# Four conditioned transformer blocks: norm factors loaded first, later loads held back, a table loaded in a wait

**Trace summary.** How to read it: one execution, slowest core, us unless ns; L and a number is a source line. 1 busy time by engine, 2 the same in 40 slices (tenths; PEclk the granted TensorE clock), 3 DMA queues, 4 the chain that set the end, 5 groups by cost and what they waited for, 6 DMA issues and landing times.

```text
span 258.8 us, 7826 instructions; the slowest of 8 cores (255.4 to 258.8 us)
## 1 busy us (share of the span) xinstructions
PE 224.5 (87%) x2521; PEld 170.5 (66%) x2521; DVE 147.9 (57%) x442; ACT 122.2 (47%) x304; POOL 28.7 (11%) x72
## 2 busy tenths in 40 slices
PE   7619997967999799989998999899979998998784
PEld 7515584643786478747874787478748875787473
DVE  5233466445775476637663766376567756871541
ACT  3212412575345653664366536653742665356431
POOL 6105001000611000100010001000100010100000
PEclk9956689999999999999999999999997999999999
DMA  6630048125343400000000000000000000000000
GB/s 105 188 129 16 1 114 197 67 47 151 101 66 98 95 0 3 4 0 3 3 5 0 3 0 3 4 1 3 3 1 3 3 3 3 0 3 3 23 4 23
DMA packets 15072, 9.53 MB, mean 37 GB/s; under 512 B 8669, under 2 KB 13362, under 8 KB 15034
## 3 DMA queue, kind: packets, MB, share of 16 engines
q1 hardware_dynamic: 13752, 8.49, 13.2%
q10 hardware_dynamic: 1282, 0.55, 1.1%
HBM read 8.69 MB, written 0.34 MB: 35 GB/s over the span
## 4 chain that ended last, share of the span: by engine, by line
PE 68%; DVE 12%; issue 10%; DMA 4%; ACT 3%; POOL 1%; DVEq 1%; ACTq 1%; POOLq 0%
PE S_bank L1256 8%; PE E_bank L1349 8%; PE E_bank L1335 8%; PE E_bank L1336 6%; PE S_bank L1281 6%; PE E_bank L1218 6%; PE E_bank L1219 5%; PE E_bank L1296 4%; DMA gain<-in_g 4%; PE E_bank L1230 2%; PE E_bank L1321 2%; PE E_bank L1206 2%; PE E_bank L1268 2%; PE E_bank L1322 2%; PE E_bank L1304 2%
## 5 line engine op out<-in xcount | busy, mean ns | idle before, releaser
L935 DVE TENSOR_REDUCE max_pad<-S_bank 128x4 f32<-128x512 f32 x64 | 40.5, 683 | 7.1 <-PE S_bank L1256 6.9
L608 ACT ACTIVATE probs<-S_bank 128x512 f32<-128x512 f32 x64 | 34.4, 611 | 14.5 <-PE S_bank L1281 13.5
L436 POOL TENSOR_TENSOR rstd<-var,neg_half 128x1 f32<-128x1 f32 x32 | 17.6, 549 | 206.9 <-DVE var L841 150.4
L1335 PE MATMUL E_bank<-h2T,w_h 128*128 128x128 f32 (+1 forms) x160 | 33.1, 288 | 0.0
L1336 PE MATMUL E_bank<-h2T_rem,w_h_rem 128*128 128x128 f32 (+1 forms) x160 | 30.9, 275 | 0.0
L641 ACT ACTIVATE gelu<-E_bank 128x512 f32<-128x512 f32 (+1 forms) x32 | 13.0, 431 | 30.2 <-PE E_bank L1336 30.1
L1256 PE MATMUL S_bank<-kT,qT 32*128 32x128 f32 x512 | 25.3, 302 | 0.8
L970 DVE TENSOR_TENSOR gated<-E_bank,gates 128x144 f32<-128x144 f32 x32 | 9.7, 303 | 28.1 <-PE E_bank L1322 21.4
L1335 PEld LDWEIGHTS E_bank<-h2T,w_h 128*128 128x128 f32 (+1 forms) x160 | 22.4, 180 | 3.9 <-issue 1.2
L1256 PEld LDWEIGHTS S_bank<-kT,qT 32*128 32x128 f32 x512 | 21.0, 202 | 5.4 <-issue 4.6
L1349 PE MATMUL E_bank<-w_f,gelu 128*128 128x144 f32 (+1 forms) x160 | 23.4, 293 | 0.7 <-ACT gelu L641 0.6
(11 more groups left out here) (136 smaller groups left out, 337.2 us busy)
## 6 DMA issues: line engine op xcount, KB each, us to landing
gates<-gates_dram SPq DMA_DIRECT2D x4, 576.0 KB, 4.2
w_ada<-in_ada SPq DMA_DIRECT2D x3, 432.0 KB
w_f<-in_f_w SPq DMA_DIRECT2D x4, 288.0 KB
w_h<-in_h_w SPq DMA_DIRECT2D x4, 288.0 KB
w_h<-in_h_w SPq DMA_DIRECT2D x3, 216.0 KB
x<-in_x ACTq DMA_DIRECT2D x2, 144.0 KB, 6.2
w_ada<-in_ada SPq DMA_DIRECT2D x1, 288.0 KB
w_o<-in_o_w SPq DMA_DIRECT2D x4, 72.0 KB
```

The source lines that it names most:

```text
L436: eng.tensor_tensor(rstd[i][:, b:b + 1], var[i][:, b:b + 1], neg_half[:, 0:1], ALU.pow)\
L608: eng.activation(probs[b][:, j, :], S_bank[j][:, :], ACT.Exp, scale=float(HD) ** -0.5)\
L935: eng.tensor_reduce(max_pad[b][:, :].rearrange("p (h r) -> p h r", h=2)[:, :, j * ROWS + MAX_ROW:j * ROWS + MAX_ROW + PAIR], S_bank[j][:, ...
L1335: eng.matmul(o, w_h[l][:, cols], h2T[:, tok], start=True, stop=False)
```

**Old kernel.**

- median of 3 runs: 260.75 us (260.56 to 260.77)
- profiled execution, its own time: 260.3 us
- its span, slowest core: 258.8 us (cores 255.4 to 258.8)
- TensorE matmul busy: 224.5 us (87%)
- VectorE busy: 147.9 us (57%)
- ScalarE busy: 122.2 us (47%)
- GpSimd busy: 28.7 us (11%)
- share of the chain that ended last: PE 68%, DVE 12%, issue 10%, DMA 4%, ACT 3%

**Reference program.**

```python
# x: (32, 128, 144), c: (32, 144); four layers in a row, 16 heads of 9, hidden 576
mod = silu(c) @ ada_w.T + ada_b                 # six vectors of 144 for each sequence
shift_msa, scale_msa, gate_msa, shift_mlp, scale_mlp, gate_mlp = split(mod, 6)
gate_msa, gate_mlp = tanh(gate_msa), tanh(gate_mlp)        # layer 0 only
h = rmsnorm(x, g1) * (1 + scale_msa) + shift_msa           # layers 1-3: layernorm
q, k, v = heads(h @ qkv_w.T + qkv_b)
q, k = rmsnorm(q, qg), rmsnorm(k, kg)                      # layer 0 only
o = softmax(q @ k.T / 3) @ v
x = x + gate_msa * (o @ proj_w.T + proj_b)
h2 = rmsnorm(x, g2) * (1 + scale_mlp) + shift_mlp
x = x + gate_mlp * (gelu(h2 @ fc1_w.T + fc1_b) @ fc2_w.T + fc2_b)
```

**Patch.** The factors g1 and g2 are loaded on SyncE's queue behind the conditioning vector and the first part of the modulation weights. SyncE then waits for the first projection's weights, loads the head factors and goes on with the rest. The clearing of the first weights' remainder rows comes first on VectorE and in two pieces. ScalarE takes the exponentials for silu ahead of clearing its pads, and uses the logarithm once more behind the first group's queries. VectorE takes silu earlier, TensorE the shifts ahead of the first flip of rows. Some stages of later groups change places, and the counts of filling transposes change.

```diff
 # SyncE
             load_c()
             load_ada(0, 0)
+            load_gains()
+
+            eng.wait_ge(setup["w_main0"], 32)
+            load_head_gains()
             load_ada(0, 1)
             load_ada(1)
             load_late(0)
             load_ada(2)
-            eng.wait_ge(setup["first_rows_clear"], 1)
+            eng.wait_ge(setup["first_rows_clear"], 2)
             load_main(0, 1)
 # ScalarE
+            def logs_again():
+
+                eng.activation(table_use[:, 3:4], table_use[:, 0:1], ACT.Ln, bias=1.0).then_inc(setup["log_table"], 1)
...
             load_x((0,))
             load_first_weights()
+            c_exps()
             clear_pads()
-            c_exps()
+            eng.activation(table_use[:, 1:2], table_use[:, 0:1], ACT.Ln, bias=1.0).then_inc(setup["log_table"], 1)
             load_x((1,))
-            load_gains()
-            eng.activation(table_use[:, 1:2], table_use[:, 0:1], ACT.Ln, bias=1.0).then_inc(setup["log_table"], 1)
+            modulated(0, 0)
+            square_heads(0, 0)
             clear_maxima()
-            modulated(0, 0)
             first_use("exp_table", 0, ACT.Exp)
-            square_heads(0, 0)
             values(0, 0)
             square_heads(0, 1)
             guess_roots(0, 0)
+            guess_roots(0, 1)
             values(0, 1)
-            guess_roots(0, 1)
             queries(0, 0)
             keep_rows(0)
             queries(0, 1)
+            logs_again()
...
 # VectorE
             def first_clears():
+                for cols in (slice(0, W_F1), slice(W_F1, W_COLS)):
+                    eng.memset(w_h_rem[0][:, cols], 0.0).then_inc(setup["first_rows_clear"], 1)
                 eng.memset(silu_rem[:, :], 1.0).then_inc(setup["silu"], 1)
                 eng.memset(silu[:, :], 0.0).then_inc(setup["silu"], 1)
-                eng.memset(w_h_rem[0][:, :], 0.0).then_inc(setup["first_rows_clear"], 1)
                 eng.memset(h1T_rem[:, :], 1.0).then_inc(setup["h1_ones"], 1)
...
+            first_clears()
             masks()
-            first_clears()
             statistics(0, 0, 0)
+            silus()
             statistics(0, 0, 1)
             normalise(0, 0, 0)
-            silus()
             normalise(0, 0, 1)
             picks()
             keep_mods(0)
-            same_tokens()
             modulated(0, 0)
             head_gains()
+            same_tokens()
             head_sums(0, 0)
             head_sums(0, 1)
             scale_heads(0, 0)
             scale_heads(0, 1)
+            keep_mods(1)
             keys(0, 0)
             keys(0, 1)
             maxima_of(0, 0, (0, 1, 2, 3))
-            keep_mods(1)
 # VectorE, last group
+                    residual(P, 1, 0)
                     shift_queries(g, 1)
                     divide(g, 0)
-                    residual(P, 1, 0)
 # TensorE
             keep_at_work(30)
-            hold(3, 3)
             eng.wait_ge(setup["silu"], 8)
+            shifts_of(0)
             flip_rows(0, 0, 0)
-            shifts_of(0)
             flip_rows(0, 0, 1)
-            keep_at_work(2)
+            keep_at_work(5)
+            hold(2, 2)
             queries_keys_values(0, 0)
             queries_keys_values(0, 1)
             shifts_of(1)
             rows_of(0)
-            keep_at_work(12)
+            keep_at_work(10)
             turn_heads(0, 0)
             turn_heads(0, 1)
             scores(0, 0)
+            hold(1, 3)
+            hold(1, 2)
             hold(0, 7)
             scores(0, 1)
-            hold(3, 4)
-            hold(1, 2)
+            hold(0, 6)
+            hold(3, 7)
             hold(1, 3)
             flip_max(0, 0)
-            hold(2, 5)
 # TensorE, first group
                     weighted_values(g, 1, (0,))
+                    flip_o(g, 0)
                     queries_keys_values(N, 1)
-                    flip_o(g, 0)
                     weighted_values(g, 1, (1,))
+                    project(g, 0)
                     weighted_values(g, 1, (2,))
-                    project(g, 0)
-                    hold(0, 17)
+                    hold(0, 19)
```

More of the change, by code:

```diff
@@ L180, in blocks_kernel @@
         gelu = sb("gelu", [128, FCT, GT])
-        table_use = sb("table_use", [128, 3])
+        table_use = sb("table_use", [128, 4])
         cT = sb("cT", [128, SEQS])
@@ L303, in load_main, with load_gains, load_head_gains @@
                 eng.dma_start(w_h_rem[l][0:REM + 1, cols], t[f"h_w{l}"][128:DIM + 1, cols]).then_inc(done, 16)
+            def load_gains():
+                for i, name in enumerate(("g1", "g2")):
+                    eng.dma_start(gain[:, i:i + 1], t[name].partition_broadcast(128)).then_inc(setup["gain"], 16)
+            def load_head_gains():
+                for i, name in enumerate(("qg", "kg")):
+                    eng.dma_start(head_gain[:, i:i + 1], t[name].partition_broadcast(128)).then_inc(setup["head_gain"], 16)
             def load_late(l):
@@ L470, in load_first_weights @@
                 eng.dma_start(w_h_rem[0][0:REM + 1, 0:W_F1], t["h_w0"][128:DIM + 1, 0:W_F1]).then_inc(setup["w_main0"], 16)
[L472 to L476, removed]
             def clear_pads():
@@ L666, in _ @@
                     exponentials(g, 0, (0,))
+                    exponentials(g, 0, (1,))
                     keep_rows(1)
-                    exponentials(g, 0, (1,))
                     exponentials(g, 0, (2,))
@@ L675, in _ @@
                     values(N, 0)
+                    copy_oT(g, 0)
                     guess_roots(N, 0)
                     exponentials(g, 1, (1,))
-                    copy_oT(g, 0)
                     exponentials(g, 1, (2,))
@@ L681, in _ @@
                     exponentials(g, 1, (3,))
+                    values(N, 1)
                     guess_roots(N, 1)
-                    values(N, 1)
                     copy_o(g, 1)
                     queries(N, 0)
+                    copy_oT(g, 1)
                     queries(N, 1)
-                    copy_oT(g, 1)
                     modulated(g, 1)
@@ L698, in _ @@
                     exponentials(g, 0, (3,))
+                    modulated(N, 0)
                     copy_o(g, 0)
-                    modulated(N, 0)
                     exponentials(g, 1, (0,))
@@ L712, in _ @@
                     copy_oT(g, 1)
+                    queries(N, 1)
                     modulated(g, 1)
-                    queries(N, 1)
                     gelus(g, 0)
@@ L1020, in _ @@
                     normalise(N, 0, 1)
+                    divide(g, 0)
                     modulated(N, 0)
-                    divide(g, 0)
                     head_sums(N, 0)
@@ L1030, in _ @@
                     divide(g, 1)
-                    keys(N, 1)
                     normalise(g, 1, 0)
@@ L1034, in _ @@
                     statistics(g, 1, 1)
+                    keys(N, 1)
                     maxima_of(N, 0, (0,))
@@ L1434, in _ @@
                     weighted_values(g, 1, (3,))
+                    o_to_tokens(g, 1)
                     turn_heads(N, 0)
-                    o_to_tokens(g, 1)
                     flip_o(g, 1)
@@ L1459, in _ @@
                     shifted_scores(g, 1)
+                    o_to_tokens(g, 0)
                     flip_rows(N, 0, 1)
-                    o_to_tokens(g, 0)
                     queries_keys_values(N, 0)
@@ L1501, in _ @@
                     o_to_tokens(g, 1)
-                    hold(1, 8)
+                    hold(1, 10)
                     flip_o(g, 1)
```

**After the run.** Run time went down by 1.5%.

The changed kernel took 256.05 us (median of 4 runs, 255.59 to 257.78) against 260.65 us for the kernel before on the same chip: a ratio of 0.9852 (95% interval 0.9822 to 0.9883), faster by 1.5% or 4.6 us. The forecast was 249.6 us with a range up to 253.0, so the direction was right and the size was not: 11 us were expected, 4.6 came. Some executions of a program on eight cores fall into a second, slower state; all medians here are of the others, and three such executions are left out of them, one of 272.27 us without the second logarithm, and 261.67 and 275.82 us of the rest without the loads.

The account below looks back on a forecast made before the run. The start was bound by VectorE's wait for the norm factors, until 16.25 us. Gains of 6.6 + 3.0 + 1.0 + 1.0 = 11.6 us, less half a microsecond for new waits, gave 249.6 us, range 246.8 to 253.0.

Parts of the forecast that it names:

- The start of the projection: First 60 us: with the factors loaded early, the projection begins at about 11.7 us instead of 18.34, 6.6 us earlier.
- the warm-up transposes: Start: thirty transposes ending at 7.98 us are the next limit, then 1.75 us of shift matmuls, shifts at 9.8 us.
- The projection's own weights: Start: first-projection weights should have landed, 552 KB of first loads against some 600 KB moved by 6 us.
- The table of the logarithm: Before the second group's root guesses: its 1.21 us load on the chain moves into a wait, about 1 us gained.
- I expect the clock to stay at 1.00: First projection: transposes fill the gap before it, so its eight matmuls take about 3.1 us instead of 6.1, 3.0 gained.
- the turns and scores: Turns and scores that ran at clock 0.62 and 0.54 give about 1 us; the rest there is VectorE's maxima.
- The swaps of the later groups: Swaps of order in later groups: put at zero, give or take 1 us.
- The 6.1 us of the forecast: First projection before the change: eight matmuls at the low clock, 1.78 + 1.44 + 1.44 + 1.44 us.
- the held loads are needed much later: Loads held on SyncE's queue: needed much later; no time was taken off for them by name.
- the sentence on the way to a slower kernel: Held modulation weights land late, clock still falls, start's gain lost, swaps cost a microsecond: about 261.5 us; slower, chance 0.02.

**Why the prediction was wrong.**

**The main cause of the result.** The first projection waited for two tiny loads, the norm factors, until 16.25 us. With them loaded first it begins 6.2 us earlier in the mean of the cores (18.5 to 12.4 us). The loads alone, in the otherwise unchanged kernel, gave 256.52 us; everything else of the change without the loads gave 261.58 us against 260.19 us. So the gain is that of the loads. What keeps it at 4.6 us is mostly TensorE's clock: on four of eight cores it falls to 0.5 near 52 us and stays there for 7 to 10 us in a stretch that TensorE sets, and the time is that of the slowest core. With 18 transposes put into the waits just ahead, and nothing else changed, that fall was gone on all cores and the kernel took 251.50 us.

**What held.** The start of the projection was forecast for 11.7 us, 6.6 us earlier, and came at 11.9 us on the slowest core, 11.9 to 12.9 us over all: 6.4 and, in the mean, 6.2 us earlier. Part of that is luck. The forecast took the warm-up transposes, ending at 7.98 us, as the next limit. They ended at 6.8 us on the slowest core, and TensorE then waited 1.36 us more for the first part of the modulation weights, up to 8.18 us. The projection's own weights had landed in time; no core waited for them. The table of the logarithm, loaded early, was put at about 1 us: where it is loaded late again, an undisturbed core takes 1.3 us longer. The Trainium skill (ScalarE: Activation LUTs, What ACT_TABLE_LOAD costs) gives about 1283 ns for the load itself; the trace has 1.28 us. The swaps of the later groups, put at zero, were zero: put back, the kernel took 256.17 us.

**The step that failed.** It was the sentence that TensorE has transposes in the gap before the projection, "so I expect the clock to stay at 1.00", worth 3.0 us there and about 1 us in the turns and scores. Every core of the changed kernel had at least 3.4 us at half clock around the projection, which took 4.1 us in the mean (4.8 us on the slowest core) instead of 3.1, against 5.5 us in the mean before. So this term measured 1.5 us, not 3.0, and the turns and scores gave nothing: the first shift of queries came 7.7 us earlier in the mean, not 10.6. The 6.1 us of the forecast were those of one core, one of the two with the longest projection. Nor is it shown that the transposes decide it: with the factors moved, nothing held and the stages in their old order, five of eight cores kept 1.00 up to 27 us, on core 3 with TensorE busy for only 1.9 of the 3 us from 9 to 12 us.

**A second step.** The forecast also said that the held loads are needed much later. On three of eight cores of the changed kernel TensorE waited 0.6 to 1.5 us behind the projection for the second part of the modulation weights, and with the loads alone 0.9 to 1.7 us on the three slowest cores. Without the hold no core waited for them, the projection began no later (12.1 to 12.5 us), and the kernel took 254.53 us, whose interval overlaps that of the loads alone (256.52 us). The changed kernel without the hold was not run.

**What was left out.** The sum had no term for a later fall of the clock; it appeared only in the sentence on the way to a slower kernel. In the kernel before, seven of eight cores had a fall of 3.4 us near 55 us, and it cost 0.7 us (29.7 against 29.0 us from the second shift to the next group's first, with and without). After the change it lies under the last modulation rows, the scores and the first up projections, lasts 6.8 or 10.2 us on four cores, and the same stretch takes 30.8 to 32.3 us instead of 27.6: 3 to 4.7 us lost. These long falls seem to go with the changed order of the stages more than with the earlier start, though the counts are small: four of eight cores had one with the order changed and the loads left as before, one of eight with the loads alone, two of eight with the factors moved and nothing held. Which of the moved stages would do it was not run. Later falls were left out too: six of eight cores had one or two of 3.4 us near 185 or 215 us, about 0.9 us each, and one core before the change.

In the mean of the eight cores the span fell by 6.1 us (257.0 to 250.9). The first shift gave 7.7 of it, the stretch to the next group's shift 0.1 where 1.0 was forecast, and groups 1 to 7 took 1.8 us more where nothing was. The slowest core then lies 3.1 us above the mean, where it lay 1.8 us above it before, and that leaves 4.8 us. The cores without a fall near 52 us come nearest to what the forecast described: 248.2 to 249.7 us of span, against 255.4 to 258.8 us before. The forecast was read from one core's chain, and the metric is the worst of eight.

**The rival that was missing.** On cores 0 and 2 alike TensorE was busy for about half of the last 4.5 us before the fall (2.5 and 2.4 us); the clock fell on core 2 only, and with the waits filled to 4.30 of 4.5 us it stayed at 1.00 on every core. The Trainium skill (TensorE: Matmul & The Clock Gate, HAM oscillation — how this bites in real kernels) describes a matmul kernel that is throttled again in each wait for a transfer, so that the work behind the wait starts cold. The trace agrees that the fall follows waits and is paid by the work behind them; here these were four short ones, of 0.17 to 0.73 us, for VectorE and ScalarE. A fall behind the first group's waits should have stood in the forecast as a rival with a chance of its own: at 3 to 5 us for the cores that it meets, 253 to 255 us.

**What stays open.** Why core 2 fell and core 0 did not, with the same work half a microsecond apart, no run tells. Groups 1 to 7 take 1.1 us longer than before on a core without a low clock, with the late swaps or without them.

**What to carry to other kernels.**

When a chain waits on a few bytes, put that load ahead of the bulk on a queue that is free; here it was worth 6 us of start. Holding the bulk back brought no earlier start, and kept TensorE waiting for the next weights on some cores. After a start is pulled in, look at every wait of TensorE ahead of a stretch that it bounds, on all cores and not on the page's one: a gain on the chain can be given back through the clock, and idle fillers, sized to the waits by the timeline, cost nothing and gave 4.5 us here. Where the time is that of the slowest of eight cores, forecast the worst core, and judge small terms of one microsecond in the trace of an undisturbed one.

**What was not expected of the hardware.**

The same program on eight cores of one chip, with starts equal within a microsecond, was granted different clocks: none, 6.8 or 10.2 us at half clock near 52 us, and 3.4 us more near 185 or 215 us on six of them. A core's span followed it: 248.2 us with 6.8 us at half clock up to its last few microseconds, 254.0 us with 20.5 us. The price depends on the stretch: in the kernel before, 3.4 us at half clock beside waits cost 0.7 us; in the changed one, where TensorE set the pace, 10.2 us cost 4.7 us.
